# Taking each RMS root one step earlier, and turning the last group's softmax sums in two halves

**Profiler page.** The page is one execution under the profiler, slowest core; times in us unless marked ns, Lnnn a source line. Parts: engine busy times, 40 slices in busy tenths (PEclk is TensorE's granted clock), DMA queues, the critical chain, the costliest instruction groups (busy, mean ns, idle before and its releaser), DMA issues.

```text
span 1580.0 us, 33020 instructions
## 1 busy us (share of the span) xinstructions
PE 1498.0 (95%) x9270; PEld 1276.6 (81%) x9271; DVE 1200.1 (76%) x2290; ACT 919.7 (58%) x2629; POOL 575.2 (36%) x519
## 2 busy tenths in 40 slices
PE   6999999996999999989999999999999999899898
PEld 6466666764777777769999999999999998788686
DVE  2667767777599999987888888888888888455663
ACT  2236656651456566557877787877787776232241
POOL 1012222217166666673444444444444441000200
PEclk7999999997999999989999999999999999999899
DMA  6414676337534346545888888898888894577531
GB/s 209 160 59 181 219 250 221 100 100 252 200 97 130 100 136 203 153 126 181 260 285 282 291 282 282 281 291 280 288 277 290 279 340 148 189 261 240 183 118 54
DMA packets 221813, 326.90 MB, mean 207 GB/s; under 512 B 21715, under 2 KB 161619, under 8 KB 217844
## 3 DMA queue, kind: packets, MB, share of 16 engines
q1 hardware_dynamic: 178052, 209.09, 41.6%
q0 software_dynamic: 23968, 84.54, 16.1%
q10 hardware_dynamic: 19664, 31.73, 5.5%
HBM read 266.70 MB, written 58.59 MB: 206 GB/s over the span
## 4 chain that ended last, share of the span: by engine, by line
PE 78%; DVE 7%; DMA 5%; ACT 4%; issue 4%; POOL 1%; ACTq 1%; SPq 1%; DVEq 0%; POOLq 0%
PE ps L1240 13%; PE ps L1226 7%; PE ps L1046 6%; PE ps L1215 4%; PE ps L1213 4%; PE ps L1214 4%; PE ps L1242 3%; PE ps L1154 3%; PE ps L1156 3%; PE ps L1155 3%; PE ps L1282 3%; PE ps L1283 3%; PE ps L1284 3%; PE ps L1070 3%; PE ps L1072 3%
## 5 line engine op out<-in xcount | busy, mean ns | idle before, releaser
L1240 PE MATMUL ps<-stage,cache 128*128 128x128 f32 x2048 | 270.6, 275 | 0.6 <-DVE ot_sb L1770 0.5
L1240 PEld LDWEIGHTS ps<-stage,cache 128*128 128x128 f32 x2048 | 251.6, 192 | 1.1 <-issue 1.0
L624 POOL DMA_INDIRECT cache<-in_v_pages,value_rows x120 | 134.9, 1124 | 231.7 <-PE ps L1242 202.3
L1731 DVE TENSOR_TENSOR key_lo<-cache,key_hi 128x544 fp32r<-128x544 f32 x256 | 201.8, 788 | 3.7 <-ACT key_hi L829 3.7
L870 ACT ACTIVATE p_all<-p_all,negmax 128x544 f32<-128x544 f32 x256 | 187.5, 732 | 0.2 <-DVE negmax L1750 0.2
L1750 DVE CUSTOM_DVE_ANT_0 p_all<-ps,mask_all 128x544 f32<-128x544 f32 x256 | 183.2, 716 | 1.4 <-issue 1.0
L880 ACT ACTIVATE stage<-ps 128x256 f32<-128x256 f32 x256 | 98.2, 384 | 130.5 <-PE ps L1227 123.9
L1213 PE MATMUL ps<-key_hi,query_hi 128*128 128x288 f32 (+1 forms) x512 | 169.3, 331 | 0.0
L829 ACT ACTIVATE key_hi<-cache 128x544 fp32r<-128x544 f32 x256 | 163.9, 640 | 2.9 <-DMA cache<-in_k_pages 2.9
L1226 PE MATMUL ps<-ident,p_all 128*128 128x128 f32 x1024 | 154.9, 274 | 7.3 <-ACT p_all L870 7.1
L1550 DVE TENSOR_TENSOR w_lo<-cache,w_hi 128x1024 fp32r<-128x1024 f32 x94 | 114.6, 1220 | 59.1 <-ACT w_hi L701 59.1
(11 more groups left out here) (243 smaller groups left out, 3597.6 us busy)
## 6 DMA issues: line engine op xcount, KB each, us to landing
cache<-in_k_pages SPq DMA_DIRECT2D x512, 128.0 KB
cache<-in_experts SPq DMA_DIRECT2D x16, 1536.0 KB, 7.3
rope_dram<-stage SPq DMA_DIRECT2D x80, 256.0 KB, 2.5
q_all<-rope_dram SPq DMA_DIRECT2D x32, 512.0 KB, 3.8
arena<-o_dram SPq DMA_DIRECT2D x30, 448.0 KB, 3.9
arena<-inverse_dram SPq DMA_DIRECT2D x30, 448.0 KB, 4.8
routed_dram<-arena ACTq DMA_DIRECT2D x47, 256.0 KB, 2.0
o_dram<-acc ACTq DMA_DIRECT2D x32, 256.0 KB
```

The source lines that it names most:

```text
L1240: mm(bank(6)[:, 0:P], v_sb[slot][:, c, hk * D:(hk + 1) * D], pt_sb[n % 2][:, c * P:(c + 1) * P], start=c == 0, stop=False)
L1731: nc.vector.tensor_tensor(key_lo[:, slot, :, keys], k_sb[slot][:, :, keys], key_hi[n % RING][:, :].rearrange("p (c k) -> p c k", k=PSIZE), ...
```

**Old kernel.**

| stretch of the profile | what runs there | TensorE busy | VectorE busy | ScalarE busy | granted clock |
|---|---|---|---|---|---|
| whole span, 1580.0 us | | 95% | 76% | 58% | 0.974 |
| 442 to 690 us | projection, norm, rotation | 238.28 | 222.62 | 147.71 | 1.00 |
| 1300 to 1338 us | last attention steps | 35.32 | 31.47 | 28.03 | 1.00 |
| 1338 to 1356 us | from attention to the output projection | 12.54 | 4.42 | 1.17 | 0.90 |
| 1356 to 1430 us | output projection | 74.00 | 43.90 | 23.29 | 0.98 |

**Task.**

```python
q = rmsnorm((x @ Wq.T).reshape(B, S, 32, 128), q_norm_w)   # t * rsqrt(mean(t*t) + eps) * w
k = rmsnorm((x @ Wk.T).reshape(B, S, 8, 128), k_norm_w)
v = (x @ Wv.T).reshape(B, S, 8, 128)
q, k = rope(q, pos), rope(k, pos)
k_all, v_all = concat([kc, k], axis=1), concat([vc, v], axis=1)   # 512 cached + 32 new keys
scores = einsum('bqhd,bkhd->bhqk', q, repeat(k_all)) * SCALE
probs = softmax(where(valid, scores, -1e30), axis=-1)
o = einsum('bhqk,bkhd->bqhd', probs, repeat(v_all)).reshape(B, S, 32 * 128)
y = einsum('bse,de->bsd', o, Wo)
```

**Change tried.** The root of tile t + 2, not t + 1, is taken in step t; the first two roots follow their squares. In the last group each row sum goes into a column that puts the first four key heads of all four sequences (sixteen query heads) ahead of the others. Those sixteen columns are transposed, inverted, stored and read back when they are complete, at the fourth step from the end, and the other sixteen at the end. The first half's broadcast is issued once the last scores are done, the load of head 3 comes between the two, and the output projection takes the heads in plain order.

```diff
@@ -160,6 +160,7 @@
         scale_raw = [arena[:, 8960 + s * (G - 1) * P:8960 + (s + 1) * (G - 1) * P] for s in range(2)]
         last_scale = arena[:, 10752:10752 + HQ * P].rearrange("p (h t) -> p h t", h=HQ)
         inverse_t = arena[0:STEPS, 15360:15360 + P]
+        last_inverse_t = [arena[0:STEPS // 2, column:column + P] for column in (15360, 15360 + P)]
         key_hi = [part(f"key_hi{i}", 10752 + i * LK, [P, LK]) for i in range(RING)]
         query_hi = [part(f"query_hi{s}", 10752 + RING * LK + s * NQ_BLK * P, [P, NQ_BLK, P]) for s in range(2)]
         y_hi, y_lo = part("y_hi", 8192, [P, KC, T]), part("y_lo", 12288, [P, KC, T])
@@ -277,6 +278,8 @@
         wblk_in, v1_in, whi_done, wsplit_done, xhi_done = map(sem, ("wblk_in", "v1_in", "whi_done", "wsplit_done", "xhi_done"))
         blk_in = [wblk_in, v1_in]
         first_mask = sem("first_mask")
+        last_stored = [sem(f"last_stored{s}") for s in range(2)]
+        last_late = sem("last_late")
         tile_hi_done, tile_split_done, xgt_hi_done = map(sem, ("tile_hi_done", "tile_split_done", "xgt_hi_done"))
         vproj_done, vstage_ready = sem("vproj_done"), sem("vstage_ready")
         vstored = [sem(f"vstored{s}") for s in range(2)]
@@ -343,6 +346,14 @@
             of = (inverse_dram[h:h + 1, 0:G - 1, :] if isinstance(h, int) else inverse_dram[bass.ds(h, 1), 0:G - 1, :])
             queue.dma_start(scale_raw[s], of.rearrange("o g t -> o (g t)").to_broadcast([P, (G - 1) * P])).then_inc(head_in[s], DMA)
 
+        def store_last(queue, half):
+
+            for n in range(BG):
+                to = last_dram[half * HQ // 2:(half + 1) * HQ // 2, n * S:(n + 1) * S]
+                queue.dma_start(to.rearrange("(k r) t -> k r t", r=REP),
+                                last_inverse_t[half][n * HK // 2:(n + 1) * HK // 2, :].rearrange("k (r t) -> k r t", r=REP))\
+                    .then_inc(last_stored[half], DMA)
+
         def half_columns(part, half):
             return part[:, half * KC // 2:(half + 1) * KC // 2, :].rearrange("p k n -> p (k n)")
 
@@ -512,13 +523,22 @@
                 sp.dma_start(wo_raw[s], wo_of).then_inc(head_in[s], DMA)
                 load_scale(sp, h, s)
 
-            for h in range(2, 4):
-                load_head(h, h % 2)
-            sp.wait_ge(inverse_stored, (G + 1) * (BG * DMA))
-            for quarter in range(4):
-                heads_of = slice(quarter * HQ // 4, (quarter + 1) * HQ // 4)
-                sp.dma_start(last_scale[:, heads_of, :].rearrange("p h t -> p (h t)"),
-                             last_dram[heads_of, :].rearrange("(o h) t -> o (h t)", o=1).to_broadcast([P, HQ // 4 * P]))                    .then_inc(last_in, DMA)
+            def load_last(half, landed):
+
+                sp.wait_ge(last_stored[half], BG * DMA)
+                for quarter in range(2 * half, 2 * half + 2):
+                    heads_of = slice(quarter * HQ // 4, (quarter + 1) * HQ // 4)
+                    sp.dma_start(last_scale[:, heads_of, :].rearrange("p h t -> p (h t)"),
+                                 last_dram[heads_of, :].rearrange("(o h) t -> o (h t)", o=1).to_broadcast([P, HQ // 4 * P]))\
+                        .then_inc(landed, DMA)
+
+            load_head(2, 0)
+            sp.wait_ge(inverse_ready, G)
+            store_last(sp, 0)
+            sp.wait_ge(scores_done, G * STEPS)
+            load_last(0, last_in)
+            load_head(3, 1)
+            load_last(1, last_late)
             sp.wait_ge(pv_done, G * STEPS)
             sp.wait_ge(x1_stored, DMA)
             for h in range(4, HQ):
@@ -833,8 +853,8 @@
 
                 for g in range(G):
                     t = n * G + g
-                    if g < G - 1 or not final:
-                        root(t + 1, (g + 1) % 2)
+                    if g < G - 2 or not final:
+                        root(t + 2, g % 2)
                     if final and g == G - 2:
                         query_high(0, 0, DMA)
                         key_high(0, 0, K_DMA, first=True)
@@ -853,7 +873,7 @@
                 split_hi(k, 1, (v1_in, 2 * DMA) if k == 0 else None, v1_blk)
             for t in range(2):
                 square(t, t, first=True)
-            root(0, 0)
+                root(t, t)
             square(2, 2)
             rope_block(0, 1, 3 * DMA, first=True)
             with act.Fori(0, NQ_BLK // 2 - 1) as h:
@@ -866,9 +886,13 @@
 
             def exponential(i, n, parity):
                 act.wait_ge(masked_max, i + 1)
+                column = n % STEPS
+                if i >= (G - 1) * STEPS:
+                    j, hk = divmod(n % STEPS, HK)
+                    column = hk // (HK // 2) * (STEPS // 2) + j * HK // 2 + hk % (HK // 2)
 
                 nc.scalar.activation(p_sb[n % RING][:, :], p_sb[n % RING][:, :], ACT.Exp, bias=negmax[:, n % RING:n % RING + 1],
-                                     scale=-1.0, accum_out=rowsum[:, parity * STEPS + n % STEPS:parity * STEPS + n % STEPS + 1])\
+                                     scale=-1.0, accum_out=rowsum[:, parity * STEPS + column:parity * STEPS + column + 1])\
                     .then_inc(exp_done, 1)
 
             def pt_out(i, n, first=False):
@@ -898,7 +922,7 @@
 
                 act.wait_ge(inverse_ready, g + 1)
                 for n in range(BG):
-                    to = inverse_dram[:, g, n * S:(n + 1) * S] if g < G - 1 else last_dram[:, n * S:(n + 1) * S]
+                    to = inverse_dram[:, g, n * S:(n + 1) * S]
                     act.dma_start(to.rearrange("(k r) t -> k r t", r=REP),
                                   inverse_t[n * HK:(n + 1) * HK, :].rearrange("k (r t) -> k r t", r=REP)).then_inc(inverse_stored, DMA)
 
@@ -963,7 +987,8 @@
                 if n in (22, 26):
                     head_split((n - 22) // 4, (n - 22) // 4)
 
-            store_inverse(G - 1)
+            act.wait_ge(inverse_ready, G + 1)
+            store_last(act, 1)
             act.wait_ge(ot_ready, G * STEPS)
             for h in range(2):
                 head_last(h, h)
@@ -1248,13 +1273,21 @@
 
                 transpose(bank(7)[0:STEPS, 0:P], rowsum[:, parity * STEPS:(parity + 1) * STEPS], ident[:, :]).then_inc(sums_turned, 1)
 
+            def last_sums_transpose(half):
+
+                sums = rowsum[:, STEPS + half * STEPS // 2:STEPS + (half + 1) * STEPS // 2]
+                transpose(bank(7)[0:STEPS // 2, 0:P], sums, ident[:, :]).then_inc(sums_turned, 1)
+
             def attention_step(i):
                 p_transpose(i, i)
                 if i % STEPS == 0 and i:
                     sums_transpose(1 - i // STEPS % 2)
+                if i == G * STEPS - HK // 2:
+                    pe.wait_ge(inverse_ready, G - 1)
+                    last_sums_transpose(0)
                 if i == G * STEPS - 1:
-                    pe.wait_ge(inverse_ready, G - 1)
-                    sums_transpose(1)
+                    pe.wait_ge(inverse_ready, G)
+                    last_sums_transpose(1)
                 if i + 2 < G * STEPS:
                     b, hk = divmod(i + 2, HK)
                     if hk % (HK // 2) == 0:
@@ -1293,22 +1326,8 @@
                     last = head_product(s, g, first)
                 last.then_inc(head_done, 1)
 
-            def first_products(s, groups, first):
-                for g in groups:
-                    if first and g == 6:
-                        pe.wait_ge(ot_ready, G * STEPS)
-                    if g == G - 1:
-                        pe.wait_ge(last_lo, s + 1)
-                    last = head_product(s, g, first)
-                if g == G - 1:
-                    last.then_inc(head_done, 1)
-
-            pe.wait_ge(head_lo, 1)
-            first_products(0, range(G - 1), True)
-            pe.wait_ge(head_lo, 2)
-            first_products(1, range(4), False)
-            first_products(0, (G - 1,), True)
-            first_products(1, range(4, G), False)
+            head_products(0, 0, first=True)
+            head_products(1, 1)
             with pe.Fori(1, HQ // 2 - 1) as h:
                 for s in range(2):
                     head_products(h * 2 + s, s)
@@ -1724,6 +1743,13 @@
                 rope_block(h * 2 + 2, 1, 0)
             for n in range(NQ_BLK - 1, ROPE_BLK):
                 rope_block(n, (n + 1) % 2, n // NQ_BLK, last=n + 2 >= ROPE_BLK, final=n + 1 == ROPE_BLK)
+            def last_inverse(half):
+
+                dve.wait_ge(sums_turned, G + half)
+                if half == 0:
+                    dve.wait_ge(inverse_stored, G * (BG * DMA))
+                nc.vector.reciprocal(last_inverse_t[half], bank(7)[0:STEPS // 2, 0:P]).then_inc(inverse_ready, 1)
+
             def key_low(m, n):
                 slot, hk = n // HK % 2, n % HK
                 keys = slice(hk * PSIZE, (hk + 1) * PSIZE)
@@ -1805,12 +1831,14 @@
                         ot_out(i - 1, (i - 1) % STEPS // HK, (i - 1) % HK, (i - 1) // STEPS % 2)
                     if n == 1 and not first:
                         inverse(g - 1)
```

(23 more changed lines are left out.)

**Predicted.** In the rotation stage VectorE and TensorE were nearly full, and TensorE was to become the limit. From 1579.8 us, 15 for the earlier roots and 6 net at attention's end came off: about 1559 us, range 1552 to 1569.

**After the run.** Change in run time: -1.7%.

After the change the kernel took 1552.12 us (median of 4 runs, 1550.08 to 1556.54), before 1580.19 us (4 runs, 1577.57 to 1580.83). The ratio is 0.9829, 95% interval 0.9805 to 0.9854: about 27 us, 23 to 31.

The account below looks back on a forecast made before the run.

Parts of the forecast that it names:

- 15 us from the earlier roots: Projection and rotation stage: roots taken a step earlier give between 9.7 and 22.9 us, taken as 15.
- 6 us from handling the last group's sums in two halves: Attention's end: TensorE's 4.98 us loss and about 2 us of slow running go, less 1 us for one more reciprocal.
- the wait would go: Rotation stage: VectorE's reciprocal, held 38 times for 22.9 us in all, finds the root's result there before it asks.
- only part of this would reach the time: Rotation stage: VectorE's saving counts only as far as TensorE can follow; its transposes stand 9.7 us for VectorE's sums.
- GpSimd might slow VectorE a little more: Rotation stage: GpSimd may slow VectorE a little, one reason for taking 15 us from 9.7 to 22.9.
- the stop between attention and the output projection: Attention's end: the reciprocal, store, broadcast, scale chain costs TensorE 4.98 us, then about 2 us of slow groups; both go, 7 us.
- The extra reciprocal: Attention's end: one more reciprocal of up to 0.94 us in VectorE's busiest steps, taken as a 1 us cost.
- The way to the slower side: Rotation: VectorE meets GpSimd more often, sums stretch half a microsecond in eighty steps, 40 us against 21, about 1599; slower 0.03.

**Why the prediction was right, with one term too small.**

The prediction was 1559 us, 15 us from the earlier roots and 6 us from handling the last group's sums in two halves; measured were 1552.12 us. That is inside the range of 1552 to 1569 by 0.12 us, far less than the 6.5 us between its fastest and slowest run: that it fell inside and not outside is luck.

The main cause of the gain is the root that is taken one step earlier: with it alone the kernel took 1559.46 us against 1581.26, 21 us of the 27. Before (a step handles one tile of 128 tokens), a sum on VectorE, the transposes and the next projection on TensorE, squares, a weight copy and the root on ScalarE, and reciprocal and scaling on VectorE followed one another, and reached the next sum but one 6.98 us later in the round read (6.89 in most): a path that closed over two steps. With the root early the same path closes over three steps, and TensorE's own work, 3.2 us a step, sets the pace: 6.40 us for two steps, 250.2 us for the rotation (from the first to the last reciprocal of this stage) instead of 269.3. That latency over two steps was the limit is shown from both sides. A second root operation for each tile made nearly every pair of steps of the kernel before 0.19 us longer, 6 us in all, and did nothing to the kernel with the early root (1559.71 against 1559.46 us). (The kernel before became 18 us slower by it, but 9 of these came with two gaps of ScalarE that look like waits for code.) And with the roots as late as before, but the weight copy moved behind them, the kernel gained 11 us, less than the 15 to 19 expected, as a path of 13.28 us over four steps was left.

Point by point:

- The prediction said that VectorE waited for the root in every second step, and that the wait would go. Right: the 22.9 us between 442 and 690 us became 0.6. It named the reason, that ScalarE takes the root a step after the squares, but not that this closes a path over two steps, which is what sets the pace.
- It said that only part of this would reach the time, 15 us in a range of 9.7 to 22.9, since TensorE becomes the limit. TensorE does become the limit, but with room enough: two steps took 6.82 us on average before and 6.33 after, so the rotation gave 19.1 us, and the kernel with the early root alone was 21 us faster. The step that was off is this term's size. The 15 us were taken between TensorE's idle time of 9.7 us and VectorE's wait. The spacing of TensorE's transposes would have come closer: before, they stood 3.67 and 3.25 us apart in turn, and 3.2 us in the last steps of the stage, which have no weight copy; at 3.2 us throughout, some 33 pairs of steps give back 0.52 us each, 17 us.
- It said that GpSimd might slow VectorE a little more. The other way: the cosine multiplication fell from 1216 to 1038 ns on average, while VectorE began to wait for TensorE just ahead of it. But this was no source of the gain. With half of GpSimd's work left out of the kernel before, the weight subtraction fell from 1225 to 679 ns and the time stayed (ratio 0.9994, 0.9979 to 1.0008), because VectorE then waited 40.2 us for the root.
- It said that the stop between attention and the output projection would go with the slow matmuls behind it, 7 us, with the first broadcast there at 2 us after the start of that stage. Right: the operands came 2.2 us after it, and the output projection took 189.0 us instead of 196.4. In the six traces without the halves this stage took 194.3 to 196.4 us, but most of that spread is a later stop of TensorE, described below. Without that stop and the slow groups behind it, both traces with the halves come to 178.5 us, and those without to 186 (185 in the one with half of GpSimd's work): 7.5 us.
- The extra reciprocal was priced at 1 us. In the timeline of after it is one transpose interval of 3.31 us where 2.53 stood before, 0.8 us. With the halves alone the kernel gained about 7 us (ratio 0.9957, 0.9939 to 0.9975), so net 6 us was near enough.
- The way to the slower side, that VectorE's sums stretch by half a microsecond beside GpSimd, did not happen: the sums took 0.68 us before and after.

What the halves gain by being issued earlier and what by being smaller was not run apart. The two traces show both. The broadcast of the last group was issued at 1345.01 us before, 3.6 us after the output projection had started, and used 8.1 us later; after the change its first half was issued at 1320.02 us, 3.5 us ahead of that stage, and used 5.7 us later:

```profile
1345.01 1.74 SPq L520 DMA_DIRECT2D arena<-last_dram  x4
```

```profile
1320.02 0.81 SPq L531 DMA_DIRECT2D arena<-last_dram  x2
```

So of the 9.5 us by which the operands came earlier in that stage, about 7 are the earlier issue and 2.4 the shorter transfer.

What stays open: from its first to its last value product attention took between 622.1 and 627.7 us in the eight traces (before, after, and the six kernels run behind them), and 624.1 and 627.7 us in the two with the halves, and the time ahead of the rotation scatters by 5 us between traces (426.3 to 431.6 us) though no kernel changed anything there. This scatter is larger than what separates the 25.3 us between the two traces from the 28 us between the medians.

**What to carry to other kernels.**

Where several engines pass tiles round, follow one chain of waits until it meets itself, and divide its latency by the number of steps that it spans; if that is above the busiest engine's work in a step, an instruction moved by one place in an engine's order can be worth more than one made faster. An operation placed behind work that it does not need (here the root behind the next tile's squares and a copy) is the first thing to look for. What such a change brings is bounded by the next limit, and the start-to-start spacing of the busiest engine in the steps in which it waits for nothing shows that bound before anything is built (here 17 us of the 19.1 measured). The sum of its idle times (here 9.7 us) understates it when its spans overlap.

**What the runs showed of the hardware.**

VectorE and GpSimd do not share their time smoothly. In the trace of after VectorE's multiplication by the cosine takes 1.23 us where a GpSimd operation is under way, and 0.69 us where it starts as one has ended:

```profile
515.82 1.12 POOL L623 TENSOR_TENSOR p_all<-cache,ot_sb 128x256 f32<-128x256 f32 x1 [1.48 <-DVE cache L1710]
...
516.25 1.23 DVE L1718 TENSOR_TENSOR p_all<-cache,ot_sb 128x512 f32<-128x512 f32 x1
...
518.38 1.11 POOL L623 TENSOR_TENSOR p_all<-cache,ot_sb 128x256 f32<-128x256 f32 x1 [0.29 <-DVE cache L1710]
...
519.45 1.29 POOL L625 TENSOR_TENSOR p_all<-cache,ot_sb 128x256 f32<-128x256 f32 x1
519.45 0.69 DVE L1718 TENSOR_TENSOR p_all<-cache,ot_sb 128x512 f32<-128x512 f32 x1 [0.55 <-PE ps L1203]
```

The slow one starts at 516.25 and the GpSimd operation ends at 516.94; from there to its end are 0.54 us. That is as if it had waited for the other to end and then run. So where VectorE waits 0.55 us for TensorE in the fast steps of after, this seems to stand in for a wait for GpSimd, and the shorter operation is much the same time booked elsewhere. The Trainium skill, "SBUF — State Buffer", section "SBUF: two separate sides", says that the pair of ports which VectorE and GpSimd share is an exclusive lock: a VectorE operation with two SBUF inputs and a GpSimd operation that reads SBUF hold it in turn, each for a whole instruction. The trace agrees for the cosine multiplication, by the 0.54 us that are left once GpSimd has ended. It agrees from the other side too: GpSimd's second operation (line 625) took 0.72 to 0.74 us seven times, each time where it had started ahead of the multiplication, which then took 1.13 to 1.27 us; it took 1.17 to 1.29 us in the other steps (GpSimd's spans are rough). The clearest case is in the output projection of before:

```profile
1466.33 9.32 POOL L657 TENSOR_TENSOR cache<-cache 128x4096 f32<-128x4096 f32 x1 [149.16 <-DMA cache<-x_dram]
...
1466.85 9.75 DVE L1786 TENSOR_TENSOR o_lo<-arena,o_hi 128x896 fp32r<-128x896 f32 x1
```

The subtraction takes 1.08 us in the heads around it. Here it takes 9.75 us, and ends 0.95 us after GpSimd's long addition. TensorE needs its result and stands for 7.7 us, and for 8.6 us after the change. The addition starts when a load from memory has landed, and TensorE's stop at it was between 6.6 and 8.6 us in the eight traces; what sets its length was not tested.

TensorE's clock was down after a single stop. In the trace of before, after 4.98 us of idle time, the granted clock is 0.52 for the next 5.1 us, the lower of its two levels (1.2 against 2.4 GHz) for nearly all of it; in that of after the same place has 1.00. The windows of before, and then of after:

```profile
1354.20:1359.30 5.10, 5.10 (x13) 4.04 (x14) 2.35 (x6) 1.67 (x3) 0.00 (x0) 0.52 0.00 0
```

```profile
1323.50:1336.00 12.50, 12.50 (x58) 10.36 (x58) 5.50 (x12) 3.35 (x7) 0.00 (x0) 1.00 0.83 267
```

The columns behind the length are the busy times of TensorE, its weight loads, VectorE, ScalarE and GpSimd with their counts, the granted clock, and the DMA share and rate. The Trainium skill, "TensorE: Matmul & The Clock Gate", section "What's actually happening", names these two levels as the states of the clock, and says that it is the lower one after idle time. The trace agrees, by the 0.52 and by the 1.28 to 1.44 us from group to group against 0.68.
